# First-rank expert rows written whole by a plain scatter, without the residual sum and its store

## The diff under test

A routed row grows from 260 to 261 numbers: behind the features it carries the two weights, the token, 1 + the standard deviation (variance times its reciprocal root, plus one), and the mean. From these x + tokens = tokens * (1 + deviation) + mean is rebuilt in the second stage. So the sum into xo, its store and their semaphores go, and the next load of x waits for the normalised rows in place of the sum. In a unit of the first rank ScalarE scales the product in place in PSUM and adds the mean, two VectorE ops add tokens * (1 + deviation) and write the row to SBUF, and a plain indirect DMA writes it to `out`. Units of the second rank take their weight straight from the loaded row and add as before. VectorE does its part for the unit after it has split the rows of the unit two ahead; in the step stage it has three small ops more for each pair.

```diff
-ROW = D + 4
+ROW = D + 5
@@ SyncE, step
-                if active(d):
-                    sp.wait_ge(x3_summed, val(d, 1, 1))
-                    hold(sp)
-                    sp.dma_start(out[rows_of(d, PT, PT), :].rearrange("(t p) f -> p t f", p=P), xo[:, :, :]).then_inc(x3_stored, 16)
                 if starts(k):
+                    if active(d):
+                        sp.wait_ge(xn_ready["3"], val(d, 1, 1))
+                        hold(sp)
                     load(nxt)
@@ ScalarE, units
-            def weighted(t, u):
+            def weighted(t, u, r):
                 n, v = unit_of(t, u), u % V2
                 act.wait_ge(out_full, n + 1)
-                act.wait_ge(sel_ready, n + 1)
-                act.wait_ge(returned[u], t * (UT * 16) + UT * 16)
                 for i in range(UT):
-                    ins = nc.scalar.activation(ysb[u][:, i, :], ps[6 + v][:, i * D:(i + 1) * D], ACT.Copy, scale=wsel[u][:, i, 0:1])
-                ins.then_inc(y_ready, 1)
+                    half = ps[6 + v][:, i * D:(i + 1) * D]
+                    if r == 0:
+                        ins = nc.scalar.activation(half, half, ACT.Identity, scale=g[u][:, i, D:D + 1], bias=g[u][:, i, D + 4:D + 5])
+                    else:
+                        if i == 0:
+                            act.wait_ge(returned[u], t * (UT * 16) + UT * 16)
+                        ins = nc.scalar.activation(ysb[u][:, i, :], half, ACT.Copy, scale=g[u][:, i, D + 1:D + 2])
+                ins.then_inc(y_scaled if r == 0 else y_ready, 1)
@@ VectorE, choices
-                    after(V.tensor_copy(pay[s][:, :, D + 2:ROW], tok[:, :].unsqueeze(2).to_broadcast([P, T, 2])))
+                    after(V.tensor_copy(pay[s][:, :, D + 2:D + 3], tok[:, :].unsqueeze(2)))
+                    dve.wait_ge(rstd_ready["3"], val(d, 1, 1))
+                    after(V.tensor_tensor(pay[s][:, :, D + 3:D + 4], vp["3"][:, 0:T].unsqueeze(2), rs["3"][:, 0:T].unsqueeze(2), ALU.mult))
+                    after(V.tensor_copy(pay[s][:, :, D + 4:D + 5], mv["3"][:, :, 0:1]))
...
                     after(V.tensor_scalar(tok[:, :], tok[:, :], float(PT), None, ALU.add))
+                    after(V.tensor_scalar(pay[s][:, :, D + 3:D + 4], pay[s][:, :, D + 3:D + 4], 1.0, None, ALU.add))
@@ VectorE, units
-            def select(t, u, r):
+            def finish(t, u, r):
                 n = unit_of(t, u)
                 dve.wait_ge(returned[u], t * (UT * 16) + UT * 16)
-                V.tensor_copy(isel[u][:, :, 0:1], g[u][:, :, D + 2:D + 3])
-                V.tensor_copy(wsel[u][:, :, 0:1], g[u][:, :, D + r:D + r + 1]).then_inc(sel_ready, 1)
+                V.tensor_copy(isel[u][:, :, 0:1], g[u][:, :, D + 2:D + 3]).then_inc(sel_ready, 1)
+                if r == 0:
+                    dve.wait_ge(y_scaled, n + 1)
+                    for i in range(UT):
+                        ins = V.scalar_tensor_tensor(out=ysb[u][:, i, :], in0=g[u][:, i, 0:D], scalar=g[u][:, i, D + 3:D + 4],
+                                                     in1=ps[6 + u % V2][:, i * D:(i + 1) * D], op0=ALU.mult, op1=ALU.add)
+                    ins.then_inc(y_ready, 1)
+                dve.wait_ge(y_ready, n + (V2 + 1))
                 dve.wait_ge(sel_ready, n + 1)
                 V.sem_inc(slot_used, 1)
 
             def unit(t, u, r):
                 hidden_low(t, u)
-                select(t, u, r)
                 if comes(t, u, 2):
                     rows_low(t, u, 2)
+                finish(t, u, r)
@@ GpSimd, step
-                if D_:
-
-                    pool.wait_ge(xn_ready["3"], val(d, 1, 1))
-                    pool.wait_ge(x3_stored, val(d, 16, 16))
-                    G.tensor_tensor(xo[:, :, :], x[slot(d)][:, :, :], pay[slot(d, 2)][:, :, 0:D], ALU.add).then_inc(x3_summed, 1)
                 if active(e):
                     send(e)
@@ GpSimd, units
                 for i in range(UT):
-                    G.indirect_dma_start(out=out, out_offset=bass.IndirectOffsetOnAxis(ap=isel[u][:, i, 0:1], axis=0),
-                                         in_=ysb[u][:, i, :], in_offset=None, bounds_check=TOK - 1, oob_is_err=False,
-                                         compute_op=ALU.add).then_inc(returned[u], 16)
+                    at = bass.IndirectOffsetOnAxis(ap=isel[u][:, i, 0:1], axis=0)
+                    if r == 0:
+                        G.indirect_dma_start(out=out, out_offset=at, in_=ysb[u][:, i, :], in_offset=None,
+                                             bounds_check=TOK - 1, oob_is_err=False).then_inc(returned[u], 16)
+                    else:
+                        G.indirect_dma_start(out=out, out_offset=at, in_=ysb[u][:, i, :], in_offset=None,
+                                             bounds_check=TOK - 1, oob_is_err=False, compute_op=ALU.add).then_inc(returned[u], 16)
```

More of the change, by code:

```diff
@@ L145, in build @@
         xT3 = ka("xT3", [P, KD, PT])
-        xo = ka("xo", [P, T, D])
+        ka("staged_biases", [P, T, D])
         pay = [ka(f"pay_{s}", [P, T, ROW]) for s in range(2)]
@@ L190, in build @@
         HALF_UNIT = NJ // UT
-        wsel = [kc(f"wsel_{u}", [P, UT, 2]) for u in range(U)]
         isel = [kc(f"isel_{u}", [P, UT, 2], i32) for u in range(U)]
@@ L227, in build @@
         scale_ready = sem("scale_ready")
-        x1_ready, x3_ready, x3_summed = sem("x1_ready"), sem("x3_ready"), sem("x3_summed")
+        x1_ready, x3_ready = sem("x1_ready"), sem("x3_ready")
         shift_ready, exp_ready, diff_ready, exp2_ready, cb_ready = (sem(s) for s in ("shift_ready", "exp_ready", "diff_ready", "exp2_ready", "cb_ready"))
@@ L235, in build @@
         scattered = [sem(f"scattered{s}") for s in range(2)]
-        x3_stored = sem("x3_stored")
         counts_ready, padded, table_ready = sem("counts_ready"), sem("padded"), sem("table_ready")
@@ L246, in build @@
         hidT_full, hT_hi, hT_lo = sem("hidT_full"), sem("hT_hi"), sem("hT_lo")
-        out_full, y_ready, sel_ready = sem("out_full"), sem("y_ready"), sem("sel_ready")
+        out_full, y_scaled, y_ready, sel_ready = sem("out_full"), sem("y_scaled"), sem("y_ready"), sem("sel_ready")
         dve_setup, act_steps, a_done, m_clear, b_steps, mb_steps = (sem(n) for n in ("dve_setup", "act_steps", "a_done", "m_clear", "b_steps", "mb_steps"))
@@ L423, in _ @@
                 sp.wait_ge(scattered[s], (PAIRS // 2 + 1) * 2 * T * 16)
-            sp.wait_ge(x3_stored, (PAIRS + 1) * 16)
             sp.sem_inc(a_done, 1)
@@ L645, in unit @@
                     rows_high(t, u, 2)
-                weighted(t, u)
+                weighted(t, u, r)
             rows_high(0, 0, 0)
@@ L702, in scales @@
                 V.tensor_tensor(dsc[s][:, 2, :], rs["0"][:, 8:12], mask_cols[:, rows_of(n, T, T)], ALU.mult).then_inc(scale_ready, 1)
-            CHOICE_STEPS = 33
+            CHOICE_STEPS = 36
             def choices(b, d, B, D_):
@@ L829, in choices @@
                 else:
-                    V.sem_inc(choice_steps, 11)
-                    k[0] += 11
+                    V.sem_inc(choice_steps, 14)
+                    k[0] += 14
                 assert k[0] == CHOICE_STEPS, k[0]
@@ L1065, in _ @@
             pool.wait_ge(dve_setup, 3)
-            G.sem_inc(x3_stored, 16)
             def power(n, q, cols):
@@ L1125, in send_back @@
                 hold(pool)
+                pool.wait_ge(sel_ready, unit_of(t, u) + 1)
+                hold(pool)
                 for i in range(UT):
-                    G.indirect_dma_start(out=out, out_offset=bass.IndirectOffsetOnAxis(ap=isel[u][:, i, 0:1], axis=0),
-                                         in_=ysb[u][:, i, :], in_offset=None, bounds_check=TOK - 1, oob_is_err=False,
-                                         compute_op=ALU.add).then_inc(returned[u], 16)
+                    at = bass.IndirectOffsetOnAxis(ap=isel[u][:, i, 0:1], axis=0)
[5 more added lines that the diff above has]
+                                             bounds_check=TOK - 1, oob_is_err=False, compute_op=ALU.add).then_inc(returned[u], 16)
             def all_returned():
```

## The program it belongs to

```python
# layer 1, last block; x is the residual stream, 16384 tokens x 256
tokens = layernorm(x)                                   # (x - mean) / sqrt(var + eps)
probs = softmax(tokens @ router_w.T)
rw, re = top_k(probs, 2);  rw = rw / rw.sum(-1)         # two ranks per token
out = tokens
for e in range(8):
    h = gelu(tokens @ w1[e] + b1[e])
    out = out + combine[:, e:e+1] * (h @ w2[e] + b2[e])  # combine holds rw at re
x = x + out
```

## The kernel as it stood

| what | value |
|---|---|
| time, median of 3 runs | 2319.73 us (2318.85 to 2325.25) |
| the profiled execution: its time, its span | 2321.02 us, 2319.0 us |
| mean granted TensorE clock, share of full speed | 0.947 |
| busy: PE, DVE, ACT, POOL | 91%, 60%, 54%, 49% |
| step stage, 60 to 1480 us: PE busy | 1346.75 of 1420.00 us |
| first-rank units and the stretch before them, 1580 to 1930 us: PE busy | 284.38 of 350.00 us |
| units, 1930 to 2290 us: PE busy | 339.66 of 360.00 us |
| sum into xo, L1105, GpSimd | 32 of 2.38 us |
| store of xo, L412 | 32 of 512 KB, 3.4 us to landing |
| scatter of routed rows, L1091; adding scatter to out, L1127, time on GpSimd | 0.98 us; 1.55 us |
| 128x4 op on VectorE, L686; 128x256 from PSUM, L671 | 0.16 us; 0.48 us |

### One profiled run, no edit

The page is one execution under the profiler, slowest core; times in us unless marked ns, Lnnn a source line. Parts: engine busy times, 40 slices in busy tenths (PEclk is TensorE's granted clock), DMA queues, the critical chain, the costliest instruction groups (busy, mean ns, idle before and its releaser), DMA issues. The chain is left out here.

```text
span 2319.0 us, 48590 instructions
## 1 busy us (share of the span) xinstructions
PE 2098.7 (91%) x14913; PEld 1913.6 (83%) x14914; DVE 1385.5 (60%) x4431; ACT 1260.0 (54%) x2742; POOL 1125.9 (49%) x959
## 2 busy tenths in 40 slices
PE   3999999999999999999999999995599999999997
PEld 2888888888888888888888888884589898989897
DVE  5577767777677776777767777665533333333332
ACT  3466655666556565556555566544245455545454
POOL 2134354444444435444345443535366666666666
PEclk9899999999999999999999999997799999999999
DMA  4001122111211112211112111113566666566664
GB/s 142 23 28 47 47 72 68 47 47 48 75 64 47 48 47 72 68 47 47 48 56 83 47 47 47 53 40 128 135 109 106 111 105 110 100 109 109 106 106 60
DMA packets 155373, 167.84 MB, mean 72 GB/s; under 512 B 19290, under 2 KB 146848, under 8 KB 155170
## 3 DMA queue, kind: packets, MB, share of 16 engines
q0 software_dynamic: 51776, 67.69, 16.3%
q1 hardware_dynamic: 101828, 96.57, 14.8%
q10 hardware_dynamic: 1568, 1.09, 0.2%
HBM read 76.57 MB, written 90.80 MB: 72 GB/s over the span
## 5 line engine op out<-in xcount | busy, mean ns | idle before, releaser
L1127 POOL DMA_INDIRECT out<-ysb,isel x272 | 421.9, 1551 | 255.9 <-ACT ysb L637 194.5
L1072 POOL TENSOR_TENSOR rs<-vp,minus_half 128x4 f32<-128x4 f32 (+1 forms) x128 | 170.6, 1333 | 760.6 <-DVE vp L686 613.9
L1091 POOL DMA_INDIRECT routed<-pay,idx x256 | 250.1, 977 | 77.1 <-issue 73.5
L1036 DVE TENSOR_TENSOR hTl<-bank,hTh 128x512 fp32r<-128x512 f32 x136 | 94.0, 691 | 241.4 <-ACT hTh L629 241.4
L664 DVE SCALAR_TENSOR_TENSOR hl<-bank,hh 128x512 fp32r<-128x512 f32 x192 | 130.5, 680 | 167.1 <-ACT hh L454 166.8
L1031 DVE TENSOR_TENSOR gTl<-bank,gTh 128x512 fp32r<-128x512 f32 x136 | 94.0, 691 | 209.4 <-ACT gTh L619 209.4
L1367 PE MATMUL bank<-b1r,ones_r 128*128 x544 | 179.9, 331 | 27.6 <-issue 23.6
L637 ACT ACTIVATE ysb<-bank,wsel 128x256 f32<-128x256 f32 x272 | 114.1, 470 | 145.2 <-PE bank L1158 144.1
L454 ACT ACTIVATE hh<-bank 128x512 fp32r<-128x512 f32 x192 | 115.0, 599 | 119.1 <-PE bank L1158 118.6
L677 DVE BATCH_NORM_STATS2 st<-x 128x6 f32<-128x256 f32 x512 | 177.4, 407 | 1.4 <-DMA x<-in_x 1.3
L624 ACT ACTIVATE hf<-bank 128x512 f32<-128x512 f32 x136 | 81.3, 598 | 170.8 <-PE bank L1158 169.9
(11 more groups left out here) (244 smaller groups left out, 7229.5 us busy)
## 6 DMA issues: line engine op xcount, KB each, us to landing
g<-routed SPq DMA_DIRECT2D x272, 130.0 KB, 2.6
out<-xo SPq DMA_DIRECT2D x32, 512.0 KB, 3.4
adj<-in_adj SPq DMA_DIRECT2D x31, 512.0 KB, 6.8
x<-in_x SPq DMA_DIRECT2D x31, 512.0 KB, 5.5
out<-ysb,isel POOLq DMA_INDIRECT x272, 3.9
routed<-cst SPq DMA_DIRECT2D x32, 130.0 KB, 2.4
routed<-pay,idx POOLq DMA_INDIRECT x256
mstage<-in_w SPq DMA_DIRECT2D x16, 256.0 KB, 5.6
```

Source lines behind the costliest of these rows:

```text
L1072: G.tensor_tensor(rs[q][:, 0:cols], vp[q][:, 0:cols], minus_half[:, 0:cols], ALU.pow).then_inc(pow_ready[q], 1)
L1091: G.indirect_dma_start(out=routed[i], out_offset=bass.IndirectOffsetOnAxis(ap=idx[s][:, i, t:t + 1], axis=0), in_=pay[s][:, t, :], in_offs ...
L1127: G.indirect_dma_start(out=out, out_offset=bass.IndirectOffsetOnAxis(ap=isel[u][:, i, 0:1], axis=0), in_=ysb[u][:, i, :], in_offset=None, ...
```

## On the chip

The kernel now needs 1.0% more time.

The changed kernel takes 2340.8 us (median of 6 runs, 2336.09 to 2348.88) against 2318.53 us of the kernel before beside it: ratio 1.0102, 95% interval 1.0075 to 1.013. It is slower by about 22 us. The profiled execution took 2348.39 us with a span of 2346.5 us, 27.5 us over the 2319.0 us of before.

The account below looks back on a forecast made before the run. TensorE was taken to set the time in the 32 graph-pair steps, with short waits for VectorE. Terms of -24 us (steps), +4 us (units) and 0 (scatters) gave 2319.7 - 20 = 2300 us; predicted 2301 us, range 2280 to 2323.

Parts of the forecast that it names:

- 24 us won in the steps: Graph-pair steps: without the sum into xo, TensorE's waits shorten, credited 0.8 us x 30 steps = -24 us.
- nothing for the scatters: Units: plain scatters instead of accumulating ones free only GpSimd and queues, credited 0.
- It just fits: 0.05 us x 68 units, +4 us: First-rank units: the hidden split behind two VectorE ops ends at 1706.3, against TensorE's need at 1706.44; +4 us.
- 1.4 were forecast: Steps: GpSimd's earlier residual add shrinks the stall of a small VectorE selection op by 1.4 us of its 2.85.
- the 0.8 forecast: Steps: VectorE reaches s2l about 1.0 us earlier; 0.8 us a step was credited over 30 steps.
- The three small VectorE ops: Steps: three new small VectorE ops give back 0.3 us, at 0.1 us of issue each.
- The way to slower: Stall only moves to another small op, three ops cost 9 us, late hidden split 14 us: 2342 us; slower 0.14.

## Afterwards

### Why the prediction was wrong

The forecast was 2301 us: 24 us won in the steps, 4 us lost in the first-rank units, and nothing for the scatters. The kernel took 2340.8.

**The main cause is the order on VectorE in the first-rank units.** VectorE's two adds stand ahead of the split of the next unit's hidden rows, and they wait for ScalarE's scaling of the product that TensorE has just finished. The 68 first-rank units went from 327.6 to 353.2 us, 0.38 us each. With the split alone moved ahead of the adds they took 330.9 us and the kernel 2320.5, as fast as before (1.0004). With the new units alone, on the steps of before, the kernel took 2346.1 us; with the new steps and the plain scatter alone, where the units weight their rows as before and have no adds, 2313.1, and there the 68 units took 321.1 us. Against these the adds cost 32 us in the changed kernel: 22 by their place, and 10 are left when they stand behind the split. Of these 10 some 4 may be the clock's, an estimate: TensorE's clock stood at 1.2 GHz for 12.9 us of these units with the reordering and for 5.1 us without the adds.

**The term that was mis-sized: "It just fits: 0.05 us x 68 units, +4 us".** The forecast put the end of the late split at 1706.3, just ahead of the product that reads it, and let the unit keep its length. Two things failed in it.

- The chain was longer than summed. From the start of ScalarE's pair (which follows the end of the product by a few hundredths) to the end of the split it took 2.05 us before, 1703.77 to 1705.82. The forecast had 2.5 (to 1706.3); after the change it was 2.77, 1762.66 to 1765.43: the in-place pair takes 0.99 instead of 0.84 us, the adds 0.87, the handoff behind them 0.17.
- The chain was not closed to a loop. Second product, ScalarE's pair, adds, split and the next second product follow one another, so their sum is a floor for the length of a unit. The product takes 1.91 us. From its end to the end of the split it is 2.80 us in the median of the 68 units, against 2.09 before. The next product starts 0.14 us after the split in the closest units. That makes 4.85 us, against 4.14 before, and TensorE's own busy time is 4.5 us a unit (308 us in 68). So before, TensorE's work set the pace, and after the change the loop does: the shortest unit took 4.87 us and the median one 4.97 (before 4.15 and 4.56). With the split ahead of the adds the floor is 1.91 + 2.27 + 0.14 = 4.32, and the shortest unit took 4.34. With the forecast's 2.5 us it would have been about 4.6, as long as TensorE's work: nothing was left for the 0.27 us that the chain took beyond the forecast.

The loop of before, from the start of a second product to the end of the next split:

```profile
1706.44 0.36 PE L1367 MATMUL bank<-b1r,ones_r 128*128 x1
...
1708.07 0.28 PE L1158 MATMUL bank<-w1h,hTl 128*128 x1
...
1709.75 0.69 DVE L1036 TENSOR_TENSOR hTl<-bank,hTh 128x512 fp32r<-128x512 f32 x1 [1.65 <-ACT hTh L629]
```

Most of the idle time stands ahead of another product than the late one. In the changed kernel the product that reads the split follows it at once, and 0.48 us of idle time marked "issue" opens ahead of the other product of the loop (its first matmul, L1377), which works on rows that are ready: 58 such waits, 29.7 us, against 21 and 11.4 before, and 32 and 15.0 with the reordering. The trace's records of TensorE's register instructions, which are not counted as busy, show what lies between. The one that waits for the split runs 0.04 us after the split's end; the load of the next unit's expert numbers, which that other product needs, starts 1.37 us after the split's end and takes 0.82 (medians; before 1.38 and 0.67). In the unit shown, the split ends at 1765.43, the load runs from 1766.78 to 1767.64, and the other product's first weights are loaded at 1768.49. So a late split makes that product late too. No run left these loads out, so what they cost by themselves is not shown.

That VectorE cannot pull the split ahead of the adds is seen in the timeline: the split starts 0.17 us after the adds, its input ready 0.56 us earlier. The Trainium skill says the same in "TensorE: Matmul & The Clock Gate", section "Architectural detail: the array is 16× 32×32, not 1× 128×128": ScalarE's and VectorE's queues are strictly first in, first out. The trace agrees.

**The steps: the mechanism was right, the credit of 24 us was not.** Without the sum into xo GpSimd's residual add came earlier, and the stall it puts on a small VectorE op shrank from 3.08 to 2.13 us, by 0.95 us where 1.4 were forecast; it fell on another op of the same chain. The Trainium skill, "SBUF — State Buffer", section "Who interferes with whom", states that a VectorE instruction with two inputs in SBUF contends with a GpSimd instruction that reads SBUF; the trace agrees, since the selection op that runs beside the residual add takes 2.13 us, and the next of its kind 0.21. TensorE's wait for the split of the shared layer (s2l) fell from 13.4 to 3.1 us. But of the 10.3 us won 5.6 came back as longer waits for the two splits of the gated expert rows at the end of a step (45.0 to 50.6). The mean of 26 steps fell from 48.31 to 48.13 us, 0.18 instead of the 0.8 forecast (by the starts of the mask copy, 210 to 1465 us).

The three small VectorE ops do not explain this. They were priced at 0.3 us a step, 9 us in all. Taking them out of the kernel with the new steps and without the adds brought it from 2313.1 to 2299.1 us (ratios to the kernel before 0.998 and 0.992), 14 us, of which 6 are waits of TensorE (51.0 to 45.0 us); but in the profiled executions only 7 of these us lie in the steps at full width. In the kernel before, the same three ops cost nothing measurable (0.9991).

What took the gain was in part the clock. One step of the kernel before, then two of the changed one, with the granted clock behind the five busy times:

```profile
1280.26:1328.05 47.79, 45.42 (x313) 40.52 (x313) 35.52 (x119) 28.49 (x64) 21.69 (x22) 0.96 0.18 56
```

```profile
1038.32:1085.38 47.06, 45.00 (x315) 40.44 (x314) 34.87 (x122) 28.40 (x64) 19.36 (x21) 0.96 0.14 46
1231.95:1279.83 47.88, 45.94 (x314) 42.03 (x313) 34.84 (x122) 28.75 (x64) 19.36 (x21) 0.93 0.13 45
```

At the clock of before a step is 0.73 us shorter, which is the forecast's 0.8; over 26 steps that would be 19 us. At a mean of 0.93, with twice the time at 1.2 GHz in the step, the gain is gone: 47.88. In the changed kernel 17 of 26 steps were such steps, before 9, and eight more at 0.8 us each take some 7 us. About another 7 us lie in the few longer steps, up to 51.0 us, where before none took over 50.4. The 4.6 us that are left of the 26 steps were lost ahead of them: the first began at 220.2 us, before at 215.6. With the new steps and without the adds the first units began no earlier than before (first split at 1656.9 us, before at 1656.24). What decides the clock stays open: the longer wait for the gated splits was the explanation tried, but with the small ops alone in the kernel before that wait was longest (up to 1.3 us) while only 4 of 26 steps were such. Why the longer steps grew was not tried.

**The scatters were not worth 0.** With the adds left out the first-rank units took 321.1 and 319.8 us with the plain scatter, against 327.6 and 327.4 with the adding one. Of this gain of about 7 us some 3 may be the clock's, an estimate: TensorE's clock stood at 1.2 GHz for 5.1 and 3.4 us of these units with the plain scatter and for 10.0 and 9.4 with the adding one. The changed kernel has the plain scatter too, so the gain probably hides a part of what the adds cost.

**The way to slower came near by luck.** The prediction's strongest way to slower had summed to 2342 us, 1 us from the measured time: no gain in the steps, 9 us for the three small ops and 14 us for the late split. The late split was the right place, but the first-rank units lost 26 us, and with the new steps and without the adds the kernel was 6 us faster than before where that sum has it 9 us slower.

### What to carry to other kernels

When an engine gets new work in a loop that another engine bounds, first write down where in its fixed order the op stands that feeds the bottleneck, and put the new work behind it: here that alone was worth 20 us, with the same instructions. Slack in such a handoff is read by closing the loop: add up the product, everything between its end and the next product, and the handoffs, and compare the sum with the bottleneck's own work of one turn. Here 4.14 us against 4.5 left room, and 4.85 did not; the fastest units of three kernels lay within 0.02 us of these sums (4.15, 4.34 and 4.87 us). And where a stage runs at the edge of two waits and of the clock, credit for one shortened wait can be lost elsewhere: 24 us were forecast from the rows, and 4.6 us of 26 steps were measured.

### What the runs showed of the hardware that was not expected

- ScalarE's pair of 128x256 from PSUM takes 0.99 us when it scales, adds a bias and writes back to PSUM in place, against 0.84 us when it only scales and writes to SBUF.
- The plain indirect scatter holds GpSimd 0.984 us where the adding one holds it 1.551, and the share of the DMA engines in the first-rank units falls from 0.65 to 0.32; the 68 units, whose own engines do the same work, then run about 7 us faster, though TensorE shows no wait for a DMA there. Some 3 us of it go with shorter times at the lower clock; why was not tried.
- Three ops of 0.16 us each made a kernel 14 us longer in one surrounding (7 of them in the steps at full width) and none in another. In kernels with the same TensorE work in the steps the lower stretches of the granted clock came in different numbers: 4, 9 and 17 of 26 steps had the longer time at 1.2 GHz.
- The load of two expert numbers into TensorE's registers took 0.82 us in the median of the changed kernel's first-rank units and 0.67 before. It stands behind the wait for the split in TensorE's own stream and started 1.37 us after the split's end.
